# Attention scores on half rows of the key tile, and the next tokens' projections moved between transposes and values

**Profile.** One profiled execution on the slowest core, in us unless ns is written; L12 is line 12 of the kernel. 1 busy time (PEld: TensorE's weight loads), 2 busy tenths in 40 slices (PEclk: granted clock), 3 DMA queues, 4 the chain that ended last, 5 costly groups with the idle time before them and its releaser, 6 DMA issues. The chain is left out here.

```text
span 1121.7 us, 24292 instructions
## 1 busy us (share of the span) xinstructions
PE 1069.0 (95%) x8672; PEld 793.0 (71%) x8672; DVE 681.7 (61%) x1358; ACT 554.8 (49%) x1147; POOL 427.5 (38%) x412
## 2 busy tenths in 40 slices
PE   5999999999997879999999999999799999999996
PEld 5578678668665657777777777777577777777774
DVE  3553553553555758888888888888635444443533
ACT  4423423423434656777777776776234343434332
POOL 4412412412414435555555555554222222222222
PEclk9999999999998889999999999999899999999999
DMA  7221021021020452222111122210000000000001
GB/s 231 52 56 37 19 56 37 19 56 37 19 47 13 111 188 48 57 63 47 47 47 47 47 48 62 49 47 10 1 1 1 19 19 19 0 19 19 19 1 38
DMA packets 47609, 49.12 MB, mean 44 GB/s; under 512 B 21728, under 2 KB 31712, under 8 KB 47584
## 3 DMA queue, kind: packets, MB, share of 16 engines
q1 hardware_dynamic: 47584, 48.78, 16.7%
HBM read 31.99 MB, written 4.19 MB: 32 GB/s over the span
## 5 line engine op out<-in xcount | busy, mean ns | idle before, releaser
L712 POOL TENSOR_TENSOR e<-e,q_inv 128x512 f32<-128x512 f32 x128 | 131.0, 1045 | 83.8 <-DVE q_inv L876 81.5
L1258 POOL TENSOR_TENSOR h_lo<-h,h_hi 128x256 f16<-128x256 f32 x112 | 75.1, 671 | 222.5 <-ACT h_hi L1291 221.7
L219 POOL TENSOR_TENSOR prob<-prob,neg_max 128x512 f32<-128x512 f32 x64 | 66.5, 1043 | 225.9 <-DVE neg_max L378 225.9
L1379 DVE TENSOR_TENSOR h<-ps_c,gate 128x256 f32<-128x256 f32 x112 | 47.1, 421 | 160.8 <-ACT gate L1287 160.5
L1287 ACT ACTIVATE gate<-ps_c 128x256 f32<-128x256 f32 x112 | 43.0, 384 | 190.8 <-PE ps_c L1452 190.7
L1066 PEld LDWEIGHTS ps_b<-ident,e 128*128 128x128 f32 x1024 | 120.9, 142 | 21.7 <-POOL e L712 1.9
L1066 PE MATMUL ps_b<-ident,e 128*128 128x128 f32 x1024 | 134.6, 275 | 1.4 <-POOL e L712 1.3
L1452 PE MATMUL ps_c<-x2T_hi,wg 128*128 128x256 f16 x448 | 104.9, 274 | 3.3 <-DVEq L1321 3.3
L1452 PE MATMUL ps_c<-x2T_lo,wg 128*128 128x256 f16 x448 | 104.8, 274 | 0.0
L1452 PE MATMUL ps_c<-x2T_hi,wu 128*128 128x256 f16 x448 | 104.7, 274 | 0.0
L1452 PE MATMUL ps_c<-x2T_lo,wu 128*128 128x256 f16 x448 | 104.6, 274 | 0.0
(11 more groups left out here) (171 smaller groups left out, 2451.4 us busy)
## 6 DMA issues: line engine op xcount, KB each, us to landing
c_raw<-in_ctx SPq DMA_DIRECT2D x32, 256.0 KB, 3.9
x_raw<-y SPq DMA_DIRECT2D x64, 128.0 KB, 2.3
xT<-in_xT SPq DMA_DIRECT2D x8, 512.0 KB, 3.5
xb<-in_x SPq DMA_DIRECT2D x8, 512.0 KB, 3.5
k_diag<-kT SPq DMA_DIRECT2D x64, 64.0 KB, 2.4
ctxT<-in_ctxT SPq DMA_DIRECT2D x32, 128.0 KB, 2.4
out<-result SPq DMA_DIRECT2D x8, 512.0 KB, 2.8
wg<-in_wgT SPq DMA_DIRECT2D x1, 1792.0 KB, 8.0
```

What stands on the lines that cost most here:

```text
L219: pool.tensor_tensor(scores, scores, neg_max[:, s % 4, :].unsqueeze(2).broadcast_to([P, HC, L]), ALU.add).then_inc(shift_done, 1)
L712: pool.tensor_tensor(es, es, q_inv[:, n, b, :].unsqueeze(2).broadcast_to([P, XH, HW]), ALU.mult)\
L1258: pool.tensor_tensor(h_lo[:, f, :], h[:, f % 2, :], h_hi[:, f, :], ALU.subtract).then_inc(h_ready, 1)
```

**Timings so far.**

| | us |
|---|---|
| median of 3 runs | 1120.21 (1119.4 to 1122.18) |
| span of the profiled execution | 1121.7 |
| TensorE matmul busy | 1069.0 (95%) |
| VectorE busy | 681.7 (61%) |
| ScalarE busy | 554.8 (49%) |
| GpSimd busy | 427.5 (38%) |
| TensorE busy between 85 and 130 us, of 45 | 44.27 |

**Reference program.**

```python
q = (x @ Wq.T + bq).reshape(b, l, 32, 16).transpose(0, 2, 1, 3)   # k and v alike
scores = jnp.einsum('bhqd,bhkd->bhqk', q, k) / math.sqrt(16)
scores = jnp.where(causal, scores, -jnp.inf)
att = jax.nn.softmax(scores, axis=-1)
out = jnp.einsum('bhqk,bhkd->bhqd', att, v)
x = _layernorm(x + out.transpose(0, 2, 1, 3).reshape(b, l, d) @ Wo.T + bo)
x = _layernorm(x + cross_attention(x, ctx))
x = _layernorm(x + W_down(silu(W_gate(x)) * W_up(x)))
```

**Change tried.**

`k_diag` becomes block diagonal over four heads on each half of its rows: heads 0 to 3 of a 128-feature group on rows 0 to 63, heads 4 to 7 on rows 64 to 127, in the same 256 columns. A score step of two becomes one step `u` with eight matmuls of 64 rows, 64 query columns and 256 moving columns, in the four quadrants of the array; the two row halves go to two PSUM banks. Then the order of a pass is written anew. Four rounds `u` each hold two steps of transposes, the first half of a `kq` of the next pass, two steps of values, one score step (in the first two rounds) and the second half of the `kq`. The second output projection of a pass moves into the next pass, between the second score step and the first transposes; the first pass is taken out of the loop. GpSimd computes `xT_lo` of the next pass after step 1 and no longer after step 5. `prob`, `neg_max` and `o` get more buffers, and the projections' PSUM banks are assigned anew.

```diff
-        k_diag = sb("k_diag", [P, DC, HC, TOK])
+        k_diag = sb("k_diag", [P, DC, HC // 2, TOK])
...
-        neg_max = sb("neg_max", [P, 4, HC])
-        prob = sb("prob", [P, 4, 512])
+        neg_max = sb("neg_max", [P, 8, HC])
+        prob = sb("prob", [P, 8, 512])
...
-        o = sb("o", [P, D])
+        o = sb("o", [P, 2, D])
...
-        def S(g):
-            return ps[:, 2 + g % 2, :]
+        def S(half):
+            return ps[:, 2 + half, :]
...
-        def o_bank(p):
-            return (M0, T(0))[p]
+        def kq_bank(n):
+            return (M0, M1)[n % 2]
...
                     for h in range(HC):
-                        sp.dma_start(k_diag[HD * h:HD * h + HD, :, h, :],
+                        sp.dma_start(k_diag[HD * h:HD * h + HD, :, h % (HC // 2), :],
                                      kT[HD * h:HD * h + HD, :, :]).then_inc(kdiag_ready, 16)
...
-                        if s == 5 and not last:
+                        if s == 1 and not last:
                             low_x(t + 1)
...
-                def attention(t, last):
-                    for s in range(8):
-                        if s >= 2:
-                            evacuate(t, s - 2)
+                def attention(t, first, last):
+                    if not first:
+                        oT(t - 1, 1)
+                    for s in range(2):
                         exp(t, s)
-                        if s == 0 and not last:
-                            act.wait_ge(v_done, 2 * t + 2)
-                            split_x(t + 1)
-                        if last and s < 3:
-                            round_cross_operand(s)
                     if not last:
+                        act.wait_ge(v_done, 2 * t + 2)
+                        split_x(t + 1)
                         act.wait_ge(kdiag_ready, 16 * HC * (t + 1))
-                        kq(t + 1, 0)
+                    for u in range(4):
+                        for s in range(2):
+                            evacuate(t, 2 * u + s)
+                        if u < 3:
+                            for s in range(2):
+                                exp(t, 2 * u + 2 + s)
+                        if not last:
+                            kq(t + 1, u)
+                        elif u < 3:
+                            round_cross_operand(u)
                     oT(t, 0)
-                    evacuate(t, 6)
-                    evacuate(t, 7)
-                    if not last:
-                        for n in range(1, 3):
-                            kq(t + 1, n)
-                    oT(t, 1)
-                    if not last:
-                        kq(t + 1, 3)
-                    else:
-                        copy_wvo()
...
-                def attention(t, last):
-                    for s in range(8):
+                def attention(t, first, last):
+                    for s in range(2):
                         masked(t, s)
+                    if not first:
+                        oT(t - 1, 1)
+                    for s in range(2):
                         row_max(t, s)
-                        if s == 0:
-                            v(t, 1)
-                        if s == 7:
+                    if not first:
+                        y_stats(t - 1, 0)
+                    v(t, 1)
+                    for u in range(1, 4):
+                        for s in range(2):
+                            masked(t, 2 * u + s)
+                        for s in range(2):
+                            row_max(t, 2 * u + s)
+                        if u == 1 and not first:
+                            y(t - 1, 1)
+                            y_stats(t - 1, 1)
+                        if u == 2:
                             normalise(t, 0)
+                    normalise(t, 1)
                     oT(t, 0)
-                    if last:
-                        normalise(t, 1)
-                        y(t, 0)
-                    else:
-                        y(t, 0)
-                        normalise(t, 1)
-                    oT(t, 1)
                     if not last:
                         v(t + 1, 0)
-                    y(t, 1)
-                with dve.Fori(0, NT - 1) as t:
-                    attention(t, False)
-                attention(NT - 1, True)
+                    y(t, 0)
+                attention(0, True, False)
+                with dve.Fori(1, NT - 1) as t:
+                    attention(t, False, False)
+                attention(NT - 1, False, True)
+                oT(NT - 1, 1)
+                y_stats(NT - 1, 0)
+                y(NT - 1, 1)
+                y_stats(NT - 1, 1)
...
-                def kq(t, n, first=False):
-                    w, bank = n // 2, M0 if n == 2 else M1
-                    for half in range(2):
-                        f = 2 * (n % 2) + half
-                        for cc in range(DC):
-                            if first and cc == DC // 2:
-                                pe.wait_ge(w_ready, 2)
-                            fs = slice(P * f, P * f + P)
-                            ins = three(bank[:, TOK * half:TOK * half + TOK], w_hi[w][:, cc, fs], w_lo[w][:, cc, fs],
-                                        xT_hi[:, cc, :], xT_lo[:, cc, :], cc)
-                    ins.then_inc(kq_done, 1)
+                def kq(t, n, half, first=False):
+                    w, f = n // 2, 2 * (n % 2) + half
+                    fs = slice(P * f, P * f + P)
+                    for cc in range(DC):
+                        if first and half == 0 and cc == DC // 2:
+                            pe.wait_ge(w_ready, 2)
+                        ins = three(kq_bank(n)[:, TOK * half:TOK * half + TOK], w_hi[w][:, cc, fs], w_lo[w][:, cc, fs],
+                                    xT_hi[:, cc, :], xT_lo[:, cc, :], cc)
+                    if half == 1:
+                        ins.then_inc(kq_done, 1)
...
-                def scores(t, s):
-                    p, cc = s // 4, s % 4
-                    if s == 0:
+                def scores(t, u):
+                    p, first = u // 2, 2 * (u % 2)
+                    if u == 0:
                         pe.wait_ge(kdiag_ready, 16 * HC * (t + 1))
-                    pe.wait_ge(masked_done, 8 * t + s + 1)
-                    for b in range(2):
-                        ts = slice(L * (2 * p + b), L * (2 * p + b) + L)
-                        ins = pe.matmul(S(s)[L * b:L * b + L, :].rearrange("p (h k) -> p h k", k=L),
-                                        qT[:, cc, ts], k_diag[:, cc, :, ts], start=True, stop=True)
+                        pe.wait_ge(kq_ready, 4 * t + 4)
+                    pe.wait_ge(masked_done, 8 * t + 2 * u + 2)
+                    pe.sem_inc(scores_begun, 1)
+                    for j in range(2):
+                        for b in range(2):
+                            ts = slice(L * (2 * p + b), L * (2 * p + b) + L)
+                            for half in range(2):
+                                rows = slice(L * half, L * half + L)
+                                ins = pe.matmul(S(half)[L * b:L * b + L, TOK * j:TOK * j + TOK]
+                                                .rearrange("p (h k) -> p h k", k=L),
+                                                qT[rows, first + j, ts], k_diag[rows, first + j, :, ts],
+                                                start=True, stop=True)
                     ins.then_inc(s_done, 1)
...
-                    p, cc = s // 4, s % 4
+                    p, first, half = s // 4, 2 * (s % 4 // 2), s % 2
                     pe.wait_ge(probT_done, 8 * t + s + 3)
-                    if cc == 0:
+                    if s % 4 == 0:
                         pe.wait_ge(o_ready, 2 * t + p + 1)
-                    if s == 0:
-                        pe.wait_ge(v_ready, 8 * t + 8)
+                    if s % 4 == 0:
+                        pe.wait_ge(v_ready, 8 * t + 4 * p + 4)
                     for k in range(4):
-                        hp = 4 * cc + k
+                        hp = 4 * (first + k // 2) + 2 * half + k % 2
...
+                    pe.wait_ge(probT_done, 8 * t + 9 + p)
                     for k in range(DC):
-                        ins = pe.transpose(o_bank(p)[:, P * k:P * k + P], o[:, P * k:P * k + P], ident[:, :])
+                        ins = pe.transpose(T(p)[:, P * k:P * k + P], o[:, p, P * k:P * k + P], ident[:, :])
                     ins.then_inc(oT_done, 1)
...
                     for cc in range(DC):
-                        ins = three((M0, M1)[p], oT_hi[:, cc, :], oT_lo[:, cc, :], w_hi[3][:, cc, :], w_lo[3][:, cc, :], cc)
+                        ins = three(M1, oT_hi[:, cc, :], oT_lo[:, cc, :], w_hi[3][:, cc, :], w_lo[3][:, cc, :], cc)
...
-                def attention(t, last):
-                    for s in range(8):
-                        scores(t, s)
-                        if s == 0:
-                            pe.wait_ge(v_ready, 8 * t + 4)
-                            v(t, 1)
```

(136 more changed lines are left out.)

**Outcome.** New time over old: 0.9707, so faster.

The changed kernel takes 1088.57 us (median of 4 runs, 1087.36 to 1091.68) against 1120.73 us before: a ratio of 0.9707, 95% interval 0.9692 to 0.9723, about 32 us less. The direction was right, but the gain was 1.6 times the 20 us forecast, and the ratio puts the time (0.9707 of 1120.21, or 1087.4 us) just under the lower end of the range.

A forecast was written before the change was run, and what follows sets the result against it. TensorE was taken to bound the self-attention: scores 4.0 us and gap 0.7 us saved, less a 1.9 us wait, net 2.8 us in each of seven passes, about 20 us, giving 1100 us, range 1088 to 1113.

The forecast's parts named there:

- The row halves run at once: Score matmuls on TensorE: both row halves overlap, judged from 32 quadrant instructions of 64 columns starting some 13 ns apart.
- the forecast of 4.0 us a pass: Self-attention scores on TensorE: about 8.1 us of a pass for eight steps, to fall by 4.0 us.
- The strongest way to the other side: Scores on TensorE: row halves issued in turn do not overlap, scores stay at 8.1 us, 1131 us; chance of slower 0.09.
- The gap of 0.73 us a pass: TensorE's wait for the mask in PSUM's eviction: 0.7 us a pass saved, as a projection now stands behind the scores.
- A new wait of 1.9 us a pass for `xT_lo`: Next tokens' projection, early in the pass: transposes end at 8.6 us, GpSimd's subtraction about 10.5, so TensorE waits 1.9 us.
- Net 2.8 us a pass: Self-attention passes: scores 4.0 and gap 0.7 less the wait of 1.9 us, in each of seven passes, about 20 us.
- The first pass is like the others: First self-attention pass: counted among the seven passes that each gain a net 2.8 us.
- the last pass gives back what its scores gain: Last self-attention pass: no projection fills its waits on the softmax chain, so its scores' gain is lost.

**Why the prediction had the right sign and too small a gain.**

The main cause of the measured outcome: TensorE bounds the self-attention, and the four quadrants halve its time for the scores, from 1.01 us for a step to 1.03 us for two, 4.0 us in each of eight passes. With the new order but scores of full height the kernel took 1109.0 us, with the quadrants 1088.6 us: 20.5 of the 33 us (from 1121.9, the kernel before beside these runs) are theirs, the other 12.9 us are the order's. Of the 4.0 us a pass about half a microsecond is not the quadrants' but the pairing's, since two full-height steps issued together took 1.87 us. The other 3.4 us (four times 1.87 less 1.03) in eight passes, less 6.0 us that the longer scores hid in a new wait for `xT_lo` (3.8 us in all, with the quadrants 9.8), make about 21, near the 20.5. The two parts do not simply add. In the old order the quadrants made the kernel slower, 1141.5 us against 1121.9, since TensorE then waited 31.5 us for the mask (5.9 before) and was busy for some 52 us at the lower clock. The new order is what lets the saving be kept.

1. *The row halves run at once.* Right. I took it from a small matmul group at the end of the self-attention, whose starts lay 13 ns apart; the sixteen score instructions of two steps now take 1.03 us, and the forecast of 4.0 us a pass held. The strongest way to the other side (halves in turn, 1131 us) fell with it. The Trainium skill, "TensorEngine Tiling (Array Packing)", Key Properties, says that different tiles can load weights and multiply in parallel; this trace agrees, with 16 instructions in 1.03 us where full-height ones took 1.01 us for half the heads.

2. *The gap of 0.73 us a pass, a score step's wait for the mask, goes.* Right: no score step waits for the mask any more.

3. *A new wait of 1.9 us a pass for `xT_lo`, the low part of the next tokens' x, which GpSimd makes.* Right in kind, too large: the idle time is 1.18 us in each of six passes and 2.71 us in the first, 9.8 us in all where I had 13.3. By my count the subtraction ended 10.5 us into the pass and the transposes 8.6; it ended at 9.9 (188.19) and they near 8.9. With ScalarE's split of the next x moved ahead of the first two exp the kernel took 1077.2 us, 11.4 less, and a pass became 1.43 us shorter; so the wait cost somewhat more than the idle time that it shows.

4. *Net 2.8 us a pass: scores 4.0, gap 0.7, wait -1.9, and nothing else.* This is the step that failed: a pass became 4.08 us shorter (41.81 to 37.73). Counted by starts over one whole pass, scores and gap together are 4.58 us less (8.67 to 4.09), as forecast (4.7). The wait costs 1.41 and not 1.9. The rest, 0.9 us, I had put at nothing, without a reason: I costed what the change removes, not what grouping does to the work that stays. Transposes and values, without the wait, take 1.52 us less (8.93 to 7.41), since those of two steps are now issued in groups, while the four `kq`, each in two halves, take 0.73 us more (11.83 to 12.56); all else is 0.12 less. That a group costs less because the array changes its shape less often would fit, but no run tested it.

5. *The first pass is like the others, and the last pass gives back what its scores gain.* Too cautious, both. By starts of TensorE's lines in the two traces:

| stretch | before, us | after, us | difference |
|---|---|---|---|
| start to the first score step | 29.5 | 27.3 | -2.2 |
| first pass | 42.8 | 37.8 | -5.0 |
| six passes | 250.8 | 226.4 | -24.4 |
| last pass, to the first matmul of the cross attention | 36.1 | 34.3 | -1.8 |
| from there to the end | 762.5 | 759.8 | -2.7 |

The first pass gained 5.0 us, with one output projection (2.9 us) moved out of it and a longer wait (2.71 us) in it; the last pass took that projection in and still came out 1.8 us shorter. The first and the last row I do not put down to the change: with full-height scores in the new order the first score step came at 29.1 us with the same opening, and the code of the last row is unchanged and took from 758.4 to 762.5 us in the five kernels of this document.

So the forecast was 20 us where the profiled executions show 36: 9.8 us of the difference lie in the seven passes (29.4 us where I had 19.6, of it 2.2 in the first), 1.8 in the last pass, 4.9 at the two ends. What the order gives by itself, 12.9 us, I had down as a loss: gap less wait, 1.2 us a pass. And the lower end of the range held nothing for terms left out.

**What to carry to other kernels.**

A matmul whose moving side is block diagonal can be cut into row halves that run at once (here 1.03 us for two steps' scores instead of 1.01 for one); price it by a group of the same shape elsewhere in the trace, from the distance between starts. But a shorter piece on the bounding engine is worth its time only if that engine has work to put into the latency that the piece used to cover: here the same quadrants gave 20 us in one order and cost 20 us in the other. When an order is rewritten, cost what it does to the pieces that stay, too, and look for the operand that is made one step too late: moving one ScalarE instruction ahead of two others was worth another 11 us.

**What the runs showed of the hardware that was not expected.**

Short waits of TensorE can cost more than their length. In the kernel with quadrant scores in the old order, a gap of 2.69 us before the second score step was followed by the lower clock in seven of the eight passes. There the granted clock fell between 0.2 us before the end of the gap and 1.3 us after it, and before the second gap (1.16 to 1.34 us) opened; it stayed down for 3 to 17 us. In one such pass it was 0.55 over 7.5 us, and sixteen score instructions took 1.99 us instead of 1.09. It does not follow each time: in that kernel's first pass gaps of 2.69 and 1.63 us left the clock alone, and in the changed kernel the gap of 2.71 us in the first pass did too (granted 1.00 from 34 to 48 us), while a gap of 2.28 us at the same place, with full-height scores in the new order, was followed by 0.59 from 40 to 44 us. What decides it was not tested. The Trainium skill, "TensorE: Matmul & The Clock Gate", The HAM clock gate, has two levels only, full and half rate; the rows agree as far as they go (1.00, and 0.50 from 174.3 to 180.5 us).
